# Four graph layers: fp16 parts in layer 2's plain products, an earlier remainder in layer 1, another end of layer 4

## The edit

Layer 2: `take_z` leaves an fp16 high part, a new VectorE step `take_low1` the remainder, and the products with `wg` are six fp16 matmuls a block (three pairs of parts for each half of the depth) in place of two fp32 ones; the weights are scaled and split on the chip during the first chunk. Layer 1: VectorE takes the second remainder before the residual of pair 0, and later ones ahead of the second of two pairs of dot products. Layer 4: units of 1024, 1024, 768, 256, 256 columns in place of 1024, 1024, 1024, 256; two buffers for the copied sums; the bias is added to all 26 blocks beforehand (`bias_rows`), and ScalarE scales the rows.

```diff
-    UNITS = [(u, min(2 * WIDE, NP - u)) for u in range(0, NP, 2 * WIDE)]
+    UNITS = [(0, 1024), (1024, 1024), (2048, 768), (2816, 256), (3072, 256)]
+    UNIT_OF = [u for u, (start, width) in enumerate(UNITS) for _ in range(0, width, P)]
...
-        ztf = zt[:, :, :].rearrange("p k n -> p (k n)")
+        z3 = [tile[:, :, :].rearrange("p k n -> p (k n)") for tile in (zt, ut)]
...
             def take_z(c):
...
-                a.activation(zt[:, :, 0:width], PZ[:, :, 0:width], ACT.Copy).then_inc(zt_ready, 1)
+                a.activation(z16[:, 0, :, 0:width], PZ[:, :, 0:width], ACT.Copy, scale=ZS).then_inc(zt_ready, 1)
...
+            def take_unit(u):
+
+                start, width = UNITS[u]
                 act.wait_ge(step_done, Q * (SW3 + u + 1))
-                act.wait_ge(prod_done, 3 * NB + 8 * u)
-                a.activation(ztf[:, 0:width], pairs[u % 2][:, :, :].rearrange("p k n -> p (k n)")[:, 0:width],
+                if u > 1:
+                    act.wait_ge(prod_done, 3 * NB + UNITS[u - 1][0] // P)
+                a.activation(z3[u % 2][:, 0:width], pairs[u % 2][:, :, :].rearrange("p k n -> p (k n)")[:, 0:width],
                              ACT.Copy).then_inc(zt_ready, 1)
+
+            def scale_pair(p):
+
+                act.wait_ge(rstd_done, 3 * HALVES + p + 1)
+                for b in range(2):
+                    k = p % 2 * 2 + b
+                    a.activation(x32[:, 2 * p + b, :], x32[:, 2 * p + b, :], ACT.Identity, scale=rstd[:, k:k + 1],
+                                 bias=nshift[:, k:k + 1]).then_inc(x_done, 1)
+
+            take_unit(0)
+            for u, scaled in ((1, range(0, 4)), (2, range(4, 8)), (3, range(8, HALVES - 3)), (4, range(HALVES - 3, HALVES - 2))):
+                for p in scaled:
+                    scale_pair(p)
+                take_unit(u)
+            scale_pair(HALVES - 2)
+            scale_pair(HALVES - 1)
...
             def attention_products(unit):
 
                 c, place = divmod(unit, 2)
-                pe.wait_ge(zt_ready, ZT1 + c + 1)
+                pe.wait_ge(z_low, c + 1)
...
-                        mm(quad[:, 2 * b, 0:D + 3], zt[:, k, at:at + P], wg[:, k, :], start=(k == 0), stop=(k == 1))
+                        for i, (part, wpart) in enumerate(((0, 0), (0, 1), (1, 2))):
+                            mm(quad[:, 2 * b, 0:D + 3], z16[:, part, k, at:at + P], w1_parts[:, wpart, k, :],
+                               start=(k == 0 and i == 0), stop=(k == 1 and i == 2))
...
                 if q == 0 and c > 0:
-                    pe.wait_ge(zt_ready, ZT1 + c)
+                    pe.wait_ge(z_low, c)
...
+            def take_low1(c):
+
+                width = widths(c)
+                dve.wait_ge(zt_ready, ZT1 + c + 1)
+                v.scalar_tensor_tensor(out=z16[:, 1, :, 0:width], in0=z16[:, 0, :, 0:width], scalar=-1.0 / ZS,
+                                       in1=PZ[:, :, 0:width], op0=ALU.mult, op1=ALU.add).then_inc(z_low, 1)
...
-                for pair in dots_of(h):
+                for pair in dots_of(h)[:1]:
                     dots0(pair)
-                take_low0(h - 1)
+                if h > DIRECT:
+                    take_low0(h - 1)
+                for pair in dots_of(h)[1:]:
+                    dots0(pair)
...
+                if 0 < c < CH and q == (2 if c == 1 else 1):
+                    take_low1(c - 1)
...
             unpack(DIRECT)
+            take_low0(1)
             residual0(0)
...
-            def scale3(p):
-                scale_rows(2 * p, 3 * HALVES + p, p % 2)
-
+            def bias_rows():
+
+                v.tensor_tensor(qcol, qcol, r3b, ALU.mult).then_inc(su_made, 1)
+                dve.wait_ge(su_made, 11)
+                for n in range(NB):
+                    v.scalar_tensor_tensor(out=x32[:, n, :], in0=bias3[:, :], scalar=qcol[:, n:n + 1], in1=x32[:, n, :],
+                                           op0=ALU.mult, op1=ALU.add).then_inc(aff_done, 1)
+
+            def add_products3(p):
+
+                for b in range(2):
+                    n = 2 * p + b
+                    dve.wait_ge(prod_done, 3 * NB + n + 1)
+                    dve.wait_ge(aff_done, 2 * NB + n + 1)
+                    v.scalar_tensor_tensor(out=x32[:, n, :], in0=banks[b][:, 0:D], scalar=r3b[:, n:n + 1],
+                                           in1=x32[:, n, :], op0=ALU.mult, op1=ALU.add).then_inc(y_done, 1)
+                dve.wait_ge(rstd_done, 3 * HALVES + p - 1)
+                variances(3 * NB + 2 * p, 2 * p, p % 2)
+
+            dve.wait_ge(x_done, 3 * NB)
+            bias_rows()
             for p in range(0, HALVES):
-                add_products(3, p, bias3[:, :], qcol, r3b)
-                if p > 0:
-                    scale3(p - 1)
-            scale3(HALVES - 1)
+                add_products3(p)
```

More of the change, by code:

```diff
@@ L128, in piece @@
             return ap if len(shape) == 1 else ap.rearrange("p (a b) -> p a b", a=shape[0])
-        s0col, s2col = piece(6), piece(6)
+        s0col, s1col, s2col = piece(6), piece(8), piece(6)
         vcol, kcol, mxc, mxp, bab, scu = piece(4), piece(4), piece(4), piece(3), piece(2), piece(7)
@@ L171, in four_graph_layers @@
         w0_parts = [tile.bitcast(F16).rearrange("p (k d) -> p k d", k=2) for tile in (biasg[:, :], t[:, 1, :], w02[:, 0, 0:D])]
+        w1_parts = spill[:, 0:6 * (D + 3)].bitcast(F16).rearrange("p (j k d) -> p j k d", j=3, k=2)
+        wg_bytes = wg[:, :, :].rearrange("p k d -> p (k d)").bitcast(F8)[:, 0:NP // 2]
         w2_parts = zone[:, 2 * NB * P:2 * NB * P + 6 * (D + 1)].bitcast(F16).rearrange("p (j k d) -> p j k d", j=3, k=2)
@@ L192, in four_graph_layers @@
         zlo_ready, s0_made, s2_made, s_pool = sem("zlo_ready"), sem("s0_made"), sem("s2_made"), sem("s_pool")
+        s1_made, w1_high, w1_rest, z_low, rows_scaled = sem("s1_made"), sem("w1_high"), sem("w1_rest"), sem("z_low"), sem("rows_scaled")
         w0_high, w0_rest, w2_high, w2_rest = sem("w0_high"), sem("w0_rest"), sem("w2_high"), sem("w2_rest")
@@ L337, in _ @@
                 left_row(c)
-            sp.wait_ge(deg_part, 2 * NB)
+            sp.wait_ge(prod_done, 2 * NB)
             sp.dma_start(b1row, b31.partition_broadcast(P)).then_inc(b1_loaded, 16)
@@ L389, in shifted_deviation @@
             def shifted_deviation(pair, place, shifts):
+                done = pair if pair < 3 * HALVES else pair - HALVES
                 inverse_deviation(pair, place, pow_done)
                 two = slice(2 * place, 2 * place + 2)
-                pool.wait_ge(pow_done, pair + 1)
+                pool.wait_ge(pow_done, done + 1)
                 g.tensor_tensor(out=nshift[:, two], in0=mv[:, two, 0], in1=rstd[:, two], op=ALU.mult).then_inc(shift_part, 1)
-                pool.wait_ge(shift_part, pair + 1)
+                pool.wait_ge(shift_part, done + 1)
                 g.tensor_tensor(out=nshift[:, two], in0=shifts, in1=nshift[:, two],
@@ L413, in _ @@
             shifted_deviation(HALVES - 1, 0, cshift[:, :])
+            pool.wait_ge(s1_made, 1)
+            g.partition_all_reduce(s1col[:, 1:2], s1col[:, 0:1], P, bass.bass_isa.ReduceOp.max).then_inc(s_pool, 1)
             n = [0]
@@ L425, in degree_roots @@
                 two = slice(2 * p, 2 * p + 2)
-                pool.wait_ge(rows_summed, p + 1)
+                pool.wait_ge(rows_summed, 2 * p + 2)
                 column(g.tensor_scalar(r3[:, two], rowsum[:, two], 1.0, None, ALU.add))
@@ L445, in _ @@
             g.partition_all_reduce(s2col[:, 1:2], s2col[:, 0:1], P, bass.bass_isa.ReduceOp.max).then_inc(s_pool, 1)
-            for pair in range(2 * HALVES, 4 * HALVES):
+            for pair in range(2 * HALVES, 3 * HALVES):
                 inverse_deviation(pair, pair % HALVES % 2)
+            for p in range(0, HALVES):
+                if p > 1:
+                    pool.wait_ge(x_done, 3 * NB + 2 * p - 2)
+                shifted_deviation(3 * HALVES + p, p % 2, pad[:, 0:2])
         @block.scalar
@@ L585, in degrees @@
                 if k == 0:
+                    act.wait_ge(w1_rest, 2)
                     act.wait_ge(adj_padded, 1)
@@ L588, in degrees @@
                 wait(act, deg_part, k)
-                a.activation(spill[:, :], adj_t[:, m, part * (NP // 2):(part + 1) * (NP // 2)],
-                             ACT.Copy, scale=1.0 / EDGE, accum_out=degp[:, part * NB + m:part * NB + m + 1]).then_inc(deg_part, 1)
+                a.activation(wg_bytes, adj_t[:, m, part * (NP // 2):(part + 1) * (NP // 2)],
+                             ACT.Copy, scale=1.0 / EDGE, saturate=False, accum_out=degp[:, part * NB + m:part * NB + m + 1]).then_inc(deg_part, 1)
             def tanh_gates(unit):
@@ L667, in layer1 @@
                             cap(GROUPS[1], GROUPS[2])
+                        if q == 5:
+                            act.wait_ge(s1_made, 7)
+                            a.activation(w1_parts[:, 0, :, 0:D + 2], wg[:, :, 0:D + 2], ACT.Copy,
```

(64 more changed lines are left out.)

## What the kernel has to compute

```python
x = ln(x + adj @ (x W) + b)                                   # layer 1
# layer 2: an attention part and a plain part, gated
attn_a = sigmoid(cat[adj @ x, x] @ Wa.T + ba)
attn_b = sigmoid(cat[adj @ x, x] @ Wb.T + bb)
h = x @ W_sa
e = where(adj != 0, exp(-leaky_relu(s_left[:, None] + s_right[None, :])), 0)
x_a = (e / (e.sum(1, keepdims=True) + 1e-5)) @ h
x_b = adj @ (x @ W_gcnb) + b_gcnb
x = ln(x + sigmoid(attn_a * x_a + attn_b * x_b))
x = ln(x + A @ (x @ W + b) / A.sum(0)[:, None])               # layer 3, A = adj != 0
h = (x @ W1.T + b1) @ W2.T + b2                               # layer 4
x = ln(x + r[:, None] * ((adj + I) @ (r[:, None] * h)))       # r = rowsum(adj + I) ** -0.5
```

## Where the time went without the edit

| what | value |
|---|---|
| median of 3 runs | 902.99 us |
| profiled execution, its time | 903.29 us |
| its span in the trace | 901.2 us |
| TensorE busy | 862.2 us (96%) |
| VectorE busy | 594.1 us (66%) |
| ScalarE busy | 451.0 us (50%) |
| GpSimd busy | 121.1 us (13%) |
| TensorE busy, 60 to 120 us | 56.97 of 60 us |
| TensorE busy, 240 to 540 us | 300 of 300 us |
| TensorE busy, 880 to 901 us | 10.07 of 21 us |
| granted TensorE clock, mean | 0.995 of full |

### Its profile

One profiled execution on the slowest core, in us unless ns is written; L12 is line 12 of the kernel. 1 busy time (PEld: TensorE's weight loads), 2 busy tenths in 40 slices (PEclk: granted clock), 3 DMA queues, 4 the chain that ended last, 5 costly groups with the idle time before them and its releaser, 6 DMA issues. The chain is left out here.

```text
span 901.2 us, 13791 instructions
## 1 busy us (share of the span) xinstructions
PE 862.2 (96%) x5208; PEld 530.7 (59%) x5208; DVE 594.1 (66%) x1591; ACT 451.0 (50%) x604; POOL 121.1 (13%) x249
## 2 busy tenths in 40 slices
PE   1989999999999999999999999999999999999995
PEld 1869888985445455545544554686455555675453
DVE  5677878779884767766677778576544443561557
ACT  2657556656896958868778779553100000000000
POOL 1001101102000130132022112122100000010112
PEclk9999999999999999999999999999999999999998
DMA  9999676411010010100000000000000000000012
GB/s 318 315 278 427 244 259 250 112 14 30 13 12 1 1 13 1 12 1 1 12 1 1 7 1 0 4 2 1 1 1 1 1 1 1 1 1 1 24 48 81
DMA packets 23692, 56.11 MB, mean 62 GB/s; under 512 B 8270, under 2 KB 17100, under 8 KB 21068
## 3 DMA queue, kind: packets, MB, share of 16 engines
q1 hardware_dynamic: 23626, 55.24, 19.2%
HBM read 51.81 MB, written 3.42 MB: 61 GB/s over the span
## 5 line engine op out<-in xcount | busy, mean ns | idle before, releaser
L896 PE MATMUL sum<-zone,xs 128*128 128x512 f16 (+1 forms) x1092 | 232.0, 364 | 0.5 <-DVE zt L1139 0.5
L789 PE MATMUL sum<-adj_t,xs 128*128 128x256 fp8e4 (+1 forms) x1688 | 229.9, 294 | 0.7 <-DVE adj_t L1200 0.7
L789 PEld LDWEIGHTS sum<-adj_t,xs 128*128 128x128 f16 x1688 | 165.4, 99 | 49.6 <-issue 1.0
L896 PEld LDWEIGHTS sum<-zone,xs 128*128 128x128 f16 x1092 | 106.6, 98 | 113.1 <-DVE zt L1139 1.0
L1363 DVE TENSOR_TENSOR zone<-zone 128x1024 f16<-128x1024 f32 (+1 forms) x91 | 104.4, 1148 | 96.6 <-ACT zone L539 96.6
L879 PE MATMUL sum<-adj_t,xs 128*128 128x512 fp8e4 (+1 forms) x728 | 158.9, 364 | 0.0
L539 ACT ACTIVATE zone<-zone 128x1024 f16<-128x1024 f32 (+1 forms) x91 | 90.3, 992 | 92.5 <-PE sum L896 83.8
L1353 DVE SCALAR_TENSOR_TENSOR zone<-zone,columns,adj_t 128x512 f32<-128x512 f32 (+1 forms) x182 | 120.9, 707 | 0.8 <-issue 0.7
L475 ACT ACTIVATE zone<-slb,columns 128x512 f32<-128x512 f32 (+1 forms) x182 | 114.7, 678 | 0.3
L879 PEld LDWEIGHTS sum<-adj_t,xs 128*128 128x128 f16 x728 | 71.1, 98 | 74.0 <-ACT zt L616 0.3
L385 POOL TENSOR_TENSOR little<-little 128x2 f32<-128x2 f32 x52 | 16.9, 325 | 625.8 <-DVE little L1212 374.6
(11 more groups left out here) (182 smaller groups left out, 851.1 us busy)
## 6 DMA issues: line engine op xcount, KB each, us to landing
zone<-in_adj_dram SPq DMA_DIRECT2D x19, 1663.5 KB, 7.8
adj_t<-in_adj_dram SPq DMA_DIRECT2D x4, 1600.0 KB, 8.9
out_dram<-x SPq DMA_DIRECT2D x6, 512.0 KB, 2.9
x<-in_x_dram SPq DMA_DIRECT2D x2, 1280.0 KB, 7.9
zone<-in_adj_dram SPq DMA_DIRECT2D x2, 832.0 KB, 8.8
zone<-in_adj_dram SPq DMA_DIRECT2D x2, 831.5 KB, 12.0
slb<-sl_rows SPq DMA_DIRECT2D x6, 256.0 KB, 4.7
zone<-in_adj_dram SPq DMA_DIRECT2D x1, 1455.6 KB, 8.4
```

Source lines behind the costliest of these rows:

```text
L789: ins = mm(bank[:, f, 0:width], parts[:, 2 * q + mi, part, f * P:(f + 1) * P], adj_t[:, 2 * q + mi, start:start + width], start=(is_first ...
L896: ins = mm(PA[:, f, 0:width], xs[:, 2 * q + mi, part, f * P:(f + 1) * P], wr[:, g % WRS, wpart, mi, 0:width], start=(q == 0 and mi == 0 an ...
```

## Measured

New time over old: 1.0031, so close to no change.

The changed kernel takes 905.65 us (median of 22 runs, 903.75 to 908.06); the kernel before, beside it, 903.26 us (22 runs). The ratio is 1.0031, with an interval of 1.0022 to 1.0039: slower by 0.3%, where 892.5 us was forecast.

A forecast was written before the change was run, and what follows sets the result against it. The prediction took TensorE to bound the kernel almost everywhere. Its terms, 5.7 + 2.5 + 3 - 1 = 10 us off, gave 892.5 us, 888 to 897.5 in 8 of 10 cases.

The forecast's parts named there:

- the price of that preparation: Layer 2's weight preparation, together with the hand-over from layer 2 to 3: charged 1 us against the gains.
- The slot that the prediction measured for the remainder step: Layer 2, between the plain sum's copy and TensorE's next chunk: 1.7 us free for about 1.2 us of work.
- the prediction's figure for a slow outcome: VectorE misses all six chunks' slots, delays weighted steps, some 2 us each; end brings nothing: about 907 us; slower, chance 0.04.
- Products: Graph-convolution products: six fp16 matmuls at 0.66 us a block for 0.88 in fp32, 5.7 us off over 26 blocks.
- Sooner remainders in layer 1: Layer 1: taking the fp16 remainder earlier removes most of TensorE's longer wait of 3.0 us, about 2.5 us off.
- The end: Last pairs: biases added beforehand, scaling on ScalarE, one pair left after the last sums; credited with only 3 us.

## Looking back

### Why the prediction was wrong

**The main cause.** The kernel became slower (905.65 us against 903.26) because of the preparation of the split weights in layer 2's first chunk of 512 columns, where the weights of the plain products are scaled and split into fp16 parts. ScalarE stands idle there for 5.1 us until VectorE has made the scale, and 1.4 us more until VectorE has written a low part, and it can't make that up: in that chunk it also does seven degree sums (row sums of the adjacency that are needed only after layer 2, some 1.6 us each), and already before the change its copy of the first plain sum, on which TensorE's next chunk waits, was only just in time. The copy starts 5.4 us late, the new step that takes the sum's fp16 remainder adds 1.2, and TensorE idles 6.1 us and then runs 24 matmuls in 6.81 us instead of 5.34 at the lower clock. With the preparation added to a kernel with fp32 products, where its result is not used, the time rose from 899.1 to 906.3 us; with the seven sums moved out of that chunk and all else as changed, TensorE waited 0.28 us and the time was 898.3 us, 0.45% under the kernel before. The account closes: 4.5 us gained at the end of layer 4, some 7 lost to the preparation, and the other parts near zero make 2.5 slower; measured were 2.4.

**The step that failed** is the price of that preparation: "At the hand-over from layer 2 to 3, and in the preparation of the weights, I charge 1 us." The preparation costs 7.2 us when it is added to fp32 products, and 6.9 us by what moving the seven sums gave back (ratios to before of 1.0031 and 0.9955, so 0.76% of 903 us). The prediction showed no row of ScalarE in that chunk. On average there was room, 49 of 60 us busy from 240 to 300 us; but in the last 10 us before the change of chunk ScalarE was busy 5.00 and 4.92 of 5 us even before the change. The slot that the prediction measured for the remainder step, 1.7 us between the end of ScalarE's copy and TensorE's next matmul, is that of a later change of chunk, 325.81 to 328.54 us; at the first one the kernel before had no slot: the copy started at 264.32, and TensorE resumed 1.1 us later, on the copy itself. The two terms below that were credited with 5.7 and 2.5 us and brought next to nothing make up the rest of the miss. That the measured time lies near 907 us, the prediction's figure for a slow outcome, is chance: that figure stood for a remainder step that misses its slot in all six chunks and an end that brings nothing, and neither came about.

**Products, forecast 5.7 us: right as work, wrong as time.** A block's product fell from 0.875 to 0.67 us, 26 x 0.205 = 5.3 us. With the seven degree sums moved, and so the stall of the preparation out, layer 2 was only 1.8 us shorter than with fp32 products (406.2 against 408.0 between its first and last attention-weighted matmul, one trace of each), and the whole kernel not measurably faster (898.3 and 899.1 us, ratios to before of 0.9955 and 0.9952). At the later changes of chunk the remainder step of 1.2 us stands on VectorE ahead of the masks, ScalarE's next rounding waits for such a mask, and the copy of the weighted sum behind it comes late. In the timeline around the second change of chunk, before:

```profile
331.05 1.01 ACT L623 ACTIVATE ut<-sum 128x1024 f32<-128x1024 f32 x1
...
333.51 2.47 PEld L896 LDWEIGHTS sum<-zone,xs 128*128 128x128 f16 x12
```

and after:

```profile
338.00 1.06 ACT L550 ACTIVATE zone<-zone 128x1024 f16<-128x1024 f32 x1 [1.76 <-DVE zone L1418]
...
340.37 1.00 ACT L635 ACTIVATE ut<-sum 128x1024 f32<-128x1024 f32 x1
...
341.43 2.76 PE L933 MATMUL sum<-zone,xs 128*128 128x512 f16 x12 [0.28 <-ACT ut L635]
```

Before, the copy ends 1.4 us ahead of the weight load that needs it; after, TensorE waits for it, five times, 1.6 us in all. The chunk pipeline's slack was spent twice: the slot was measured for the plain sum, and the step behind it was not followed to the other sum. A further 1.8 us go to longer waits for the gated mix (2.2 before, 4.0 after), 1.2 of them at the hand-over from layer 2 to 3. There the last mix starts 3.4 us after layer 3's first matmul, before the change 2.2; the last remainder step, 0.7 us, is new on VectorE shortly ahead of it, but how much of the 1.2 us it makes was not tested. That the remainder fits its own slot was right: in all later chunks, and in the first one once ScalarE was on time, TensorE waited at most 0.3 us for it.

On the passes the Trainium skill ("FP8 and Floating Point Precision", section "TensorE Precision Notes") says that true fp32 takes four passes through the array. The traces agree: one fp32 matmul of 259 columns costs 0.44 us (it shows as two instructions of 0.22), one of fp16 0.11.

**Sooner remainders in layer 1, forecast 2.5 us: next to nothing.** The wait for the remainder is gone (4.6 us before, 0.2 after), yet layer 2 starts at the same 209.7 us. In three other kernels with the same new layer 1 it started at 208.4 to 209.4 us, so at most 1.3 of the 2.5 us is there. In the timeline, before:

```profile
62.87 5.22 PE L789 MATMUL sum<-adj_t,xs 128*128 128x256 fp8e4 x32
67.92 0.61 PE L779 MATMUL quad<-idb,slb 128*128 128x128 bf16 x8
68.37 8.02 PE L789 MATMUL sum<-adj_t,xs 128*128 128x256 fp8e4 x72
```

and after, with ScalarE's cast that the codes wait for:

```profile
61.38 2.98 ACT L513 ACTIVATE adj_t<-adj_t 128x3328 uint8<-128x3328 f32 x1 [2.61 <-DMA adj_t<-in_adj_dram]
...
66.50 0.73 PE L814 MATMUL quad<-idb,slb 128*128 128x128 bf16 x8 [2.32 <-issue]
67.02 9.61 PE L824 MATMUL sum<-adj_t,xs 128*128 128x256 fp8e4 x72
```

The row of the adjacency that is cast at 61.38 had just come in; cast, packed and coded it reaches TensorE at 66.5 us. TensorE comes to it sooner, waits 2.3 us there in place of 3.0 a little earlier, and takes 9.61 us for 72 matmuls, where it took 8.02. The extra 1.6 us are the lower clock behind the wait (granted 0.50 from 68 to 70 us). Before the change the same loss lay behind the earlier wait: the 32 matmuls that took 5.22 us then take 3.66 after it. So the wait and its loss moved one place on; a wait ahead of a later wait was taken for time.

**The end, forecast 3 us: right, and a little more.** Layer 4 took 98.2 us in place of 102.4, and with layer 2's products back in fp32 and the rest of the change kept the whole kernel took 899.1 us in place of 903.6. VectorE no longer holds up the products (TensorE waited for it three times there, 2.6 us in all, and no longer does), and one pair remains behind the last sums.

### What to carry to other kernels

Before work is added to a helper engine, look at that engine in the last steps before the hand-over that the main engine waits for, not at its average load: where it runs there without a gap, most of a delay arrives at the hand-over (here 6.5 us of waiting made the copy 5.4 us late), and moving a handful of unrelated instructions out of that stretch can matter more than the change itself (here it gave back 6.9 us). A shorter matmul stream gains only as far as the next operand is ready sooner, so follow each new step on a helper to every copy behind it, not only to the one that it was made for. A wait that is removed counts only if the next thing that TensorE needs was already there.

### What the runs showed of the hardware

- An idle stretch of TensorE can cost more than its length. At the change of chunk in the changed kernel the granted clock fell from 1.00 to 0.50 (1.2 GHz) while TensorE stood idle, 6.1 us in all, and was back at 1.00 about 2.9 us after the restart: 1.5 us lost (24 matmuls in 6.81 us instead of 5.34). The Trainium skill ("TensorE: Matmul & The Clock Gate", section "Part 1: The HAM clock gate") says that the throttled state is the default and that activity releases it; the granted 0.50 just after the idle stretch agrees. After 4.7 us idle, with the preparation added to fp32 products, the clock came back only about 5.9 us after the restart, 2.9 us lost; after 2.0 us, with the weights' scale made in layer 1, none was lost (24 matmuls in 5.35 us). The loss does not simply grow with the idle time, and like stretches can differ: in layer 1 the changed kernel lost 1.6 us behind 2.3 us idle (72 matmuls in 9.61 us), while with the seven degree sums moved it lost none behind 2.2 us (8.02 us).
- GpSimd's maximum over all partitions shows as 0.38 us, but in the kernel with the scale made in layer 1 GpSimd did nothing else that the profile shows from 151.8 to 167.9 us, and the deviation behind it kept VectorE waiting 3.8 us. In the changed kernel the maximum's input was ready at 214.4 us and GpSimd's step before it ended at 223.1, yet its 0.39 us start at 228.9. How much of such a span the reduction itself holds was not measured.
